# Query and key copies interleaved by threes, partner rows on ScalarE's queue, three slots for transposed heads

## The edit

Copy number n of a part goes to rows n, n+3, n+6, ... of 96 instead of rows 32n to 32n+31, for queries and keys alike. The partner rows of the first head group are loaded by ScalarE, after its copy of the last group's first transposed head, instead of by SyncE after the first operands. `qk_parts` has three slots. Of the second query group's operands the second half is asked for before the values' stores are waited for. BESIDE_AT moves from the third transposed head to the projection named `qkv 2, 1`; FREED and LANDED are constants of the model that orders the steps at build time.

```diff
-TURNED_SLOTS, PARTS_SLOTS = 2, 2
+TURNED_SLOTS, PARTS_SLOTS = 2, 3
...
-        def scalar_part(act, beside):
+        def scalar_part(act, beside, load_first_pairs):
...
+                if (g, kind, *x) == LOAD_EARLY_AT:
+                    load_first_pairs(act)
                 beside(act, n)
...
-                sp.dma_start(tile[DH * n:DH * n + DH, :, at:at + width].bitcast(F32),
+                sp.dma_start(tile[n:3 * DH:3, :, at:at + width].bitcast(F32),
                              src.rearrange("(h d) s -> d h s", h=HG)).then_inc(landed or qk_in[a][g], 16)
...
-    def load_pairs(sp, a):
+    def load_pairs(eng, a):
...
-            sp.dma_start(tile[MAX_ROWS:Q_ROWS, :, :].bitcast(F32),
+            eng.dma_start(tile[MAX_ROWS:Q_ROWS, :, :].bitcast(F32),
...
     def load_first_operands(sp):
 
-        before["pairs_stored"](sp)
         before["normalised"](sp)
         before["heads_stored"](sp, KG // QG)
         load_qk(sp, 0, 0)
-        load_pairs(sp, 0)
+
+    def load_first_pairs(act):
+
+        before["pairs_stored"](act)
+        before["normalised"](act)
+        load_pairs(act, 0)
...
         load_v(sp, 0, 0)
+        before["heads_stored"](sp, KG)
+        load_qk(sp, 0, 1, 2, 1)
         before["stored"](sp)
-        load_qk(sp, 0, 1, 2, 1)
         load_v(sp, 0, 1)
         load_last_weights(sp)
+        before["pairs_stored"](sp)
         load_pairs(sp, 1)
...
-LOAD_AT, BESIDE_AT, BESIDE_PACE = (KG - 1, "qkv", 0, 1), (KG - 1, "turn_qk", 2), 2.0
+LOAD_AT, BESIDE_AT, BESIDE_PACE = (KG - 1, "qkv", 0, 1), (KG - 1, "qkv", 2, 1), 2.0
 LOAD_EARLY_AT = (KG - 1, "turn_qk", 0)
...
-    FREED = 14.0
-    LANDED = {(0, 1, 0): 8.0, (0, 1, 1): 27.0}
+    FREED = 20.0
+    LANDED = {(0, 1, 0): 8.0, (0, 1, 1): 28.0}
```

More of the change, by code:

```diff
@@ L1221, in attention @@
     return {"sync": sync_part, "load_first_operands": load_first_operands,
-            "load_early_operands": load_early_operands, "gpsimd_start": gpsimd_start,
+            "load_early_operands": load_early_operands, "load_first_pairs": load_first_pairs, "gpsimd_start": gpsimd_start,
             "add": add, "cut": cut, "divide": divide, "tensor_step": tensor_step,
@@ L1956, in _ @@
             def _(act):
-                first["scalar"](act, lambda eng, n: [scalar_step(eng, *x) for x in beside.get(n, [])])
+                first["scalar"](act, lambda eng, n: [scalar_step(eng, *x) for x in beside.get(n, [])],
+                                att["load_first_pairs"])
                 for x in rest:
```

## What the kernel has to compute

```python
x = x + 0.5 * ffn(layernorm(x))     # ffn: 64 inputs, each through 16 hidden units
x = x + attention(layernorm(x))
x = x + 0.5 * ffn(layernorm(x))

def attention(x):
    q, k, v = split(x @ Wqkv.T + bqkv)
    q, k = rope(q), rope(k)
    att = softmax(causal(q @ k.T / sqrt(32)))
    return (att @ v) @ Wproj.T + bproj
```

## Where the time went without the edit

| what | us |
|---|---|
| median of 3 runs | 663.83 |
| lowest, highest | 662.79, 678.97 |
| the profiled execution's own time | 666.92 |
| its span, slowest core (core 3) | 665.1 |
| spans of the eight cores | 649.5 to 665.1 |

### One profiled run, no edit

One profiled execution on the slowest core, in us unless ns is written; L12 is line 12 of the kernel. 1 busy time (PEld: TensorE's weight loads), 2 busy tenths in 40 slices (PEclk: granted clock), 3 DMA queues, 4 the chain that ended last, 5 costly groups with the idle time before them and its releaser, 6 DMA issues.

```text
span 665.1 us, 9025 instructions; the slowest of 8 cores (649.5 to 665.1 us)
## 1 busy us (share of the span) xinstructions
PE 574.9 (86%) x3280; PEld 357.7 (54%) x3280; DVE 423.0 (64%) x1022; ACT 280.9 (42%) x610; POOL 256.3 (39%) x143
## 2 busy tenths in 40 slices
PE   0688988898897478999899999999999996998685
PEld 0434765666775365645355554464555544664553
DVE  4866788566443258878565885577756756444772
ACT  2515133412010013523664656554565654445554
POOL 0170440151443454500874626635367377201000
PEclk9967999999999878786899998999799995999779
DMA  8902064246049927899100593009900070000002
GB/s 210 282 32 64 33 169 118 77 126 176 19 140 190 175 77 186 182 164 175 41 0 2 116 194 71 1 1 164 199 19 1 2 220 18 1 0 1 2 36 91
DMA packets 56860, 62.75 MB, mean 94 GB/s; under 512 B 4304, under 2 KB 40144, under 8 KB 56752
## 3 DMA queue, kind: packets, MB, share of 16 engines
q1 hardware_dynamic: 56816, 62.18, 40.1%
HBM read 39.63 MB, written 22.64 MB: 94 GB/s over the span
## 4 chain that ended last, share of the span: by engine, by line
PE 60%; DMA 13%; DVE 9%; ACT 7%; SPq 6%; issue 2%; POOL 2%; ACTq 0%; POOLq 0%; DVEq 0%
PE ps L446 12%; PE ps L1084 10%; PE ps L1101 9%; PE ps L1056 8%; DMA s_q<-q_t 6%; PE ps L1121 4%; SPq L936 4%; PE ps L1681 3%; DMA q_t<-f_qk_parts 3%; PE ps L434 2%; DMA f_x_sb<-in_x 2%; PE ps L1065 2%; ACT f_hid L513 2%; PE ps L394 2%; DVE s_y_den L1219 1%
## 5 line engine op out<-in xcount | busy, mean ns | idle before, releaser
L1159 ACT ACTIVATE s_probs<-ps 128x512 f32<-128x512 f32 (+3 forms) x384 | 159.6, 504 | 87.7 <-PE ps L1084 85.7
L1186 DVE TENSOR_REDUCE s_chunk_max<-ps 128x1 f32<-128x512 f32 x192 | 126.9, 683 | 54.4 <-PE ps L1056 54.4
L1024 POOL TENSOR_TENSOR s_sums<-s_probs 128x2048 f32<-128x2048 f32 (+1 forms) x26 | 111.3, 4280 | 91.3 <-ACT s_probs L1159 61.4
L1056 PE MATMUL ps<-s_k,s_q 96*128 96x512 f32 (+1 forms) x320 | 125.6, 450 | 20.2 <-DVE s_chunk_max L1183 14.2
L1084 PE MATMUL ps<-s_q,s_k 106*128 106x512 f32 (+3 forms) x384 | 124.9, 394 | 7.5 <-ACT s_probs L1159 7.2
L446 PE MATMUL ps<-f_w_mm,f_xt 128*128 128x512 f32 x480 | 120.5, 406 | 3.5 <-DVE f_xt L592 3.5
L361 POOL TENSOR_TENSOR f_products<-f_qkv,f_rope 128x512 f32<-128x512 f32 x48 | 60.5, 1289 | 134.3 <-DVE f_qkv L622 120.4
L446 PEld LDWEIGHTS ps<-f_w_mm,f_xt 128*128 128x128 f32 x480 | 91.4, 194 | 25.3 <-DVE f_xt L592 5.1
L1084 PEld LDWEIGHTS ps<-s_q,s_k 106*128 106x128 f32 x384 | 72.4, 198 | 49.1 <-ACT s_probs L1159 29.1
L1056 PEld LDWEIGHTS ps<-s_k,s_q 96*128 96x128 f32 x320 | 63.9, 209 | 56.7 <-DVE s_chunk_max L1183 21.6
L1183 DVE CUSTOM_DVE_ANT_0 ps<-ps,s_masks_bf 128x256 f32<-128x256 f32 (+1 forms) x128 | 70.9, 562 | 25.2 <-PE ps L1056 25.0
(11 more groups left out here) (98 smaller groups left out, 648.6 us busy)
## 6 DMA issues: line engine op xcount, KB each, us to landing
s_k<-k_t SPq DMA_DIRECT2D x21, 512.0 KB, 14.1
k_t<-f_qk_parts SPq DMA_DIRECT2D x32, 256.0 KB, 4.2
s_q<-q_t SPq DMA_DIRECT2D x21, 256.0 KB, 16.0
q_t<-f_qk_parts SPq DMA_DIRECT2D x16, 256.0 KB, 3.6
v_all<-f_qkv SPq DMA_DIRECT2D x4, 1024.0 KB, 6.6
s_v<-v_all SPq DMA_DIRECT2D x8, 512.0 KB, 17.5
f_x_sb<-in_x SPq DMA_DIRECT2D x3, 1024.0 KB, 6.8
f_qkv<-in_w_qkv SPq DMA_DIRECT2D x4, 768.0 KB, 14.5
```

The costliest lines, as they stand in the source:

```text
L1024: eng.tensor_tensor(out, source, probs[:, tile_at[x] % PROB_SLOTS, :, c0:], ALU.add)\
L1056: mm = pe.matmul(bank[:, 0:width], q_sb[a][0:3 * DH, h, row:row + P], k_sb[a][0:3 * DH, h, GTOK * c:GTOK * c + width], start=True, stop=True)
L1159: act.activation(probs[:, tile % PROB_SLOTS, h, c0:GTOK], ps[:, ST_BANKS[n % len(ST_BANKS)], c0:GTOK], ACT.Exp)\
L1186: dve.tensor_reduce(largest, scores, AX_X, ALU.max).then_inc(max_free, 1)
```

## Expected

Bound by one chain ending in TensorE standing still, behind VectorE, ScalarE and a store that must free a slot. 663.8 - 15.1 (wait and clock) + 3.6 (ScalarE's issues) = 652.3 us, range 644 to 662 us.

## Measured

The edit saved 1.6% of the run time.

The changed kernel takes 652.14 us (median of 4 runs, lowest 651.68) where the kernel before takes 663.31 us; the ratio is 0.9842, with a 95% interval of 0.9803 to 0.9882: 1.6% faster, some 10.5 us. The cores span 636.0 to 650.1 us.

A forecast was written before the change was run, and what follows sets the result against it.

The forecast's parts named there:

- The chain of the forecast: Last token group, after the first score chunks: TensorE waits for VectorE, VectorE for ScalarE, ScalarE 16.78 us for a store.
- The stall: Last token group, after the first score chunks: TensorE's 12.71 us of idle time would go with a third slot.
- The clock: Twelve projection matmuls right behind the idle time: TensorE's clock stays up, 5.32 us becomes 2.90 us, a gain of 2.42 us.
- ScalarE's issues of the partner rows: On ScalarE's queue, where it has heads to copy: issues may hold it 1.88 and 1.70 us, giving back 3.6 us.
- the sum of 11.5 us: Whole forecast gain: 15.1 us taken off the path less 3.6 us given back, from 663.8 to 652.3 us.
- The spread rows: Loads of rows spread by threes: land faster, by half at best, mostly protecting the gain; no time of their own summed.
- The fear that the stall would merely move to the fourth head: Strongest way to end slower: fourth head's slot waits as the third's did, 12.7 us stay, some 8 us added, 672 us.

## Looking back

### Why the prediction was right

The main cause is the third slot for transposed heads. With it alone the kernel took 0.9834 (0.9727 to 0.9942) of the time before, the whole change 0.9842 (0.9803 to 0.9882); with two slots and all the rest of the change the fastest run was 659.97 us, where the kernel before had 658.58 us on the same chip. The forecast was 652.3 us, and 652.14 us were measured. The mechanism was right; that the number was met so closely is luck, as the terms below show.

The chain of the forecast, in the kernel before on its slowest core (core 3): start, us, what; L295 is the store of a transposed head.

```profile
221.20 1.50 SPq L295
...
222.75 12.24 DMA q_t<-f_qk_parts
...
235.07 0.59 ACT f_qk_parts L527
...
235.69 0.04 DVE f_qk_parts L639
...
236.30 0.42 DVE ps L1183
...
236.83 0.58 PE ps L1056
```

- The chain was read rightly. TensorE's long wait was put down to VectorE's mask-and-maximum, but VectorE stood behind the low part of a head, that behind ScalarE's copy of the same head, and that behind a store which had to free one of two slots. With the third slot alone TensorE's wait there fell from 11.47 to 1.21 us on core 4. In the stretch from the last token group's four projections in a row to the end of its last projection, the longest wait of TensorE fell from 10.8 to 1.7 us in the mean of the eight cores, and to 2.0 us with the whole change.
- The stall was priced at 12.71 us, from the slowest core. The eight cores had 7.0 to 12.7 us, mean 10.8 us, and small waits remain: all TensorE waits within that stretch fell from 13.1 to 4.1 us with the whole change, by 9.0 us. The term was 3.7 us too large.
- The clock was to give 2.42 us, because twelve projection matmuls ran in 5.32 us behind the stall and in 2.90 us later. Right behind the stall the eight cores took 4.13 to 5.32 us, mean 4.9 us; with the third slot alone they took 2.90 to 2.93 us there on cores 0, 1 and 4 to 7, and 3.32 us on cores 2 and 3, whose granted clock was 0.90 in the mean of the span. So about 2.0 us came back in that place. With the whole change some of it was spent again: on cores 0 and 1 a later projection took 5.09 and 4.50 us, and two more matmuls of score chunks lie in the stretch. Of the 10.0 us by which the stretch shrank, 1.0 us is not waiting. Against that the term was 1.4 us too large.
- ScalarE's issues of the partner rows were to give back 3.6 us. They took 0.51 and 0.48 us on core 1 and 0.72 and 1.47 us on core 0, and held the next copy for 0.75 and 1.95 us; no wait of TensorE for it is seen there, as the next transposed head came some 5 us later. So the sum of 11.5 us came out near the 10.0 us of the stretch because a cost that did not come covered two gains that were too large by 5.1 us together.
- The spread rows were to let loads land faster, by half at best, and to protect the gain rather than to make it. In the changed kernel the loads landed 1.3 to 1.4 times as fast with them on core 4 (a median of 11.2 instead of 15.0 us for the keys, 13.1 instead of 18.1 us for the queries). The spread rows alone gave 1.0002 (0.9957 to 1.0047). Putting the rows of the changed kernel back in blocks left a wait of TensorE of 3 to 4 us on three cores, where the fourth head waited for the store as the forecast feared; the time, 0.9882 (0.9847 to 0.9917), does not tell this from the whole change. On core 0 of the changed kernel that wait is there too, with 2.83 us of TensorE standing still.
- The fear that the stall would merely move to the fourth head, at 672 us, did not come about. With the slot alone and everything else as before, no wait above 2.0 us is left in the stretch on any core.

What remains open: the stretch is 39.3 us with the slot alone and 40.2 us with the whole change (38.7 and 39.1 us on cores 4 to 7). The earlier chunks, the partner rows on ScalarE's queue and the layout together bring nothing that can be told from zero. With the rows in blocks the changed kernel's stretch is 42.2 us, so something else in the change costs what the layout repays; which part was not tried. Nor is it settled whether the 2 us between the stretch's end and the span's end (405.0 to 403.0 us) belong to the change. On cores 4 to 7 alone it is 403.9 us before and 403.1 us after, and 401.2 to 404.4 us in the experiments' kernels. In the changed kernel it runs from 399.2 to 409.7 us over the eight cores, a wider range than the stretch has (38.3 to 43.9 us), and the slowest core is the one with 409.7 us.

### What to carry to other kernels

When a trace blames a fast instruction for a long wait, follow that engine's own program order back until a wait for memory comes up: here three engines stood in a row behind one store. A store that frees a buffer and is issued behind big loads can take much longer than its like: here one took 12.24 us to land, where the stores of query heads took 3.6 us in the median. One more buffer at that place gave the whole gain, and the rearranging of the loads around it gave nothing without that buffer that the times show. Price such a stall by the mean over the cores (10.8 and not 12.71 us here), and expect later short waits to spend part of what the clock gives back.

### What the runs showed of the hardware

A somewhat shorter stall did not save the clock. On core 4 of the experiments' kernels twelve projection matmuls took 5.32 us after 9.76 us of standing still, 5.01 us after 6.60 us with some chunks behind it, 4.95 us after 4.33 us, and 2.92 us where TensorE kept working but for 1.21 us. Short waits went either way: with the third slot alone one of 1.97 us was followed by a projection of 2.92 us on core 1 and of 4.45 us on core 5, where the granted clock from 230 to 240 us was 1.00 and 0.83. The stretch from 221 to 230 us of the kernel before, core 4, columns as in the stretches of the result:

```profile
221.00:230.00 9.00, 0.00 (x0) 0.00 (x0) 0.14 (x1) 0.58 (x1) 0.58 (x1) 0.53 0.94 211
```

The same stretch with the slot alone, core 4:

```profile
221.00:230.00 9.00, 9.00 (x46) 7.54 (x45) 7.20 (x20) 1.18 (x2) 7.40 (x6) 1.00 0.84 234
```

TensorE did nothing for nine microseconds and its granted clock was 0.53 in the mean, near the lower of the two levels (1.2 GHz); in the other kernel it worked all through and stayed at 1.00, the upper one (2.4 GHz).

Spreading 32 rows over partitions by threes brought the median landing of a query copy from 18.1 to 13.1 us and of a key copy from 15.0 to 11.2 us (core 4, in the changed kernel), with the same 56860 packets in the pages of before and after; by itself it moved the time by nothing. The Trainium skill, page "SBUF — State Buffer", section "Door 1: The DMA port swizzle", says that partitions 0 to 31 and 32 to 63 share the same eight of the sixteen ports for DMA and that those from 64 on use the other eight. By that rule of the Trainium skill's page a copy in a block of 32 rows has eight ports and one spread by threes over 96 rows has all sixteen, but 21 or 22 of its 32 rows still lie on the first eight: as an estimate, a copy moved alone would take two thirds of the time, and three copies moved together would gain nothing. The measured fall by about a quarter agrees with that in direction; no run here shows single ports.
